# A decoder layer on eight cores: squares of a head's own and rope part added before the norm sums, one chunk of the attention output turned earlier, the opening reordered

### What is the reference?

```python
x = x + attn(layernorm(x))
x = x + ffn(layernorm(x))

# attn(h)
q = (rmsnorm(h @ q_a_w) @ q_b_w).reshape(B, T, 16, 192)
kv_raw = h @ kv_a_w                       # 512 latent + 16 * 64 rope
kv = (rmsnorm(kv_raw[..., :512]) @ kv_b_w).reshape(B, T, 16, 256)
k = concatenate([kv[..., :128], kv_raw[..., 512:].reshape(B, T, 16, 64)], -1)
v = kv[..., 128:]
scores = where(causal, q @ k.T / sqrt(192), lowest)
attn = softmax(scores) @ v                # per head
return attn.reshape(B, T, 2048) @ o_w

# ffn(h)
sc = h @ Wr.T                             # 32 experts
m = one_hot of the two highest of sc, summed
g = softmax(sc) * m; g = g / (g.sum() + 1e-8)
out = sum over s of g[s] * (h @ U[s]) @ V[s]          # rank 16 each
return out * (0.9 + 0.2 * (g @ sigmoid(attr @ Wa)))
```

### What does the change do?

The squares of the own part and the rope part are written as float32 and added by VectorE before the norm sums, so nk and nq are 4 products each in place of 8. For the queries the rope part lies in one half of the partitions; the sum is made there, and the other half is copied. The attn_spill turn of chunk 0 (heads 0 to 14) goes to a place of its own and is issued in head 14, ahead of the x loads for the output stage; ua and va are loaded in quarters once it has landed. The second norm of chunk 0 and its turn are made in the last head. In the opening x comes first in the queue, ScalarE loads its table early and normalizes chunks 0 to 2, the turns of chunks 0 to 3 have PSUM banks of their own, and the product for the expert attributes is made later. Chunks 12 to 15 of h are turned by the DMA queue and not by TensorE.

```diff
--- before.py
+++ after.py
@@ -100,13 +100,10 @@
 
 (S_MEAN, S_VAR, S_VARR, S_T0, S_RSTD, S_MEAN1, S_VAR1, S_VARR1, S_T01, S_RSTD1, S_NEGM1, S_ZR,
  S_S2G, S_DEN, S_REC, S_GA, S_F0, S_F1, S_F2) = range(19)
-S_P1 = 20
-S_NM = 25
-S_MB = 26
-TR_AT = ((5, 7, 9, 10), (4, 6, 8, 10), (4, 6, 8, 10), ())
+TR_AT = ((5, 7, 9, 10), (4, 6, 8, 10), (), ())
 LN_AT = ((0, 2, 4, 8), (0, 2, 4, 6), (0, 2, 4, 6), ())
 
-SEMS = ("const", "ident", "set_rdy", "h1_mb", "h1_rdy", "small", "awb_pe", "aw_act", "x_in0", "x_in1", "x_in2", "x_in3",
+SEMS = ("const", "ident", "set_rdy", "eps", "ha_mb", "ha_rdy", "small", "awb_pe", "aw_act", "x_in0", "x_in1", "x_in2", "x_in3",
         "w_in0", "w_in1", "w_in2", "w_in3", "w_in4", "w_in5", "w_in6", "w_in7", "w_in8", "w_in9",
         "w_in10", "w_in11", "w_in12", "w_in13", "ln_var", "ln_log", "ln_rstd", "h_rdy", "t_pe",
         "t_ev", "a_pe", "a_ev", "ks_rdy", "ks_pe", "rk_log", "rk_rdy", "kvl_ev", "kr_st0", "kr_st1",
...
@@ -164,15 +161,15 @@
     v = [("v", h, t) for t in range(4)]
     nk, nq = [("nk", h, 0)], [("nq", h, 0)]
     if h == 0:
-        order = kn + v[:2] + qr + nk + qn + v[2:3] + nq + v[3:]
+        order = kn + v[:1] + qr + nk + qn + v[1:2] + nq + v[2:]
     elif h == NH - 1:
         order = qn + kn[:2] + nq + kn[2:] + v[:1] + nk + v[1:]
     elif qr:
         order = qr[:1] + kn + qr[1:] + nk + qn + v[:1] + nq + v[1:]
     else:
         order = kn + qn[:1] + nk + qn[1:] + v[:1] + nq + v[1:]
-    size = {"kn": (4, 216), "qn": (12, 216), "qr": (12, 216), "v": (16, 57), "nk": (8, 110),
-            "nq": (8, 110)}
+    size = {"kn": (4, 216), "qn": (12, 216), "qr": (12, 216), "v": (16, 57), "nk": (4, 110),
+            "nq": (4, 110)}
     return [(kind, at, t, *size[kind]) for kind, at, t in order]
 
 
@@ -189,7 +186,7 @@
 def sq_done(h, kind):
 
     first = "nq" if h == NH - 1 else "nk"
-    return 14 * h + (14 if kind != first else 8 if first == "nq" else 6)
+    return 8 * h + (4 if kind == first else 8)
 
 
 def fill_table(h):
@@ -249,6 +246,10 @@
     return A_OW + 2048 * k if k < 14 else O_AW0 + 2048 * (k - 14)
 
 
+def at_base(c):
+    return P_H2 if c == 0 else P_AT[c % NA]
+
+
 def build():
     nc = bass.Bass("TRN2", target_bir_lowering=False)
 
@@ -333,17 +334,21 @@
 
 
         def ln_at(c):
-            return S_P1 if c == 1 else 5 * (c % 2)
+            return 5 * c if c < 4 else 5 * (c % 2)
+
+        def tr_bank(c, half):
+            return 2 * c + half if c < 4 else 6 + half
 
         def wait_h(e, c):
-            if c == 1:
-                e.wait_ge(S["h1_rdy"], 1)
+            if c < 3:
+                e.wait_ge(S["ha_rdy"], c + 1)
             else:
-                e.wait_ge(S["h_rdy"], max(c, 1))
+                e.wait_ge(S["h_rdy"], c - 2)
 
         def sync_program(e):
+            sync_load_xa(e, 0)
             e.dma_start(B(O_ID, 128), ident_h).then_inc(S["ident"], 16)
-            for c in range(4):
+            for c in range(1, 4):
                 sync_load_xa(e, c)
             e.dma_start(B(O_KEEP, 128), keep_h).then_inc(S["const"], 16)
             e.dma_start(F(F_QLN, 12), qln).then_inc(S["const"], 16)
@@ -362,6 +367,8 @@
                         for c in (4 * g + 4 + r, 4 * g + 5 + r):
                             wait_h(e, c - 4)
                             sync_load_xa(e, c)
+                    if g == 2 and r % 2 == 0:
+                        sync_turn_h(e, 12 + r // 2)
                     e.wait_ge(S["a_ev"], 12 * g + 4 + r + 1)
                     e.dma_start(kr_spill[128 * r:128 * r + 128, 512 * g:512 * g + 512],
                                 B(P1_KRS + 512 * (n % NK), 512)).then_inc(S[f"kr_st{n % NK}"], 16)
@@ -379,11 +386,12 @@
                     sync_store_at(e, h, qg)
                     if h == NH - 2 and qg == 1:
                         e.wait_ge(S["pj_ev"], G_BASE[NH - 1] + 4)
+                        e.wait_ge(S["at_st2"], 16 * 19)
+                        sync_turn(e, 0, 0, 15, "at_pre")
                         sync_load_xr(e, 0)
                         sync_load_xr(e, 1)
             e.wait_ge(S["pj_ev"], G_BASE[NH])
             e.wait_ge(S["s_pe"], NS * (NH - 1))
-            sync_turn(e, 0, 0, 15, "at_pre")
             sync_load_xr(e, 2)
             sync_store_at(e, NH - 1, 0)
             e.wait_ge(S["at_st0"], 16 * 21)
@@ -392,8 +400,10 @@
             sync_load_xr(e, 3)
             sync_load_at(e, 2)
             sync_load_at(e, 3)
-            for qg in range(1, 4):
-                sync_store_at(e, NH - 1, qg)
+            sync_store_at(e, NH - 1, 1)
+            sync_store_at(e, NH - 1, 2)
+            sync_turn_h2(e, 0)
+            sync_store_at(e, NH - 1, 3)
             e.wait_ge(S["at_ev"], 4 * NH)
             sync_load_xr(e, 4)
             sync_load_xr(e, 5)
@@ -414,7 +424,7 @@
                 if i + NA < NTC:
                     e.wait_ge(S["o_pe"], 4 * (i + 1))
                     sync_load_at(e, i + NA)
-                if i < NTC - 1:
+                if 1 <= i < NTC - 1:
                     sync_turn_h2(e, i)
                 if i >= 2 and i - 2 + NX < NTC:
                     c = i - 2
@@ -427,6 +437,14 @@
         def sync_load_xa(e, c):
             e.dma_start(XA(c), x[128 * c:128 * (c + 1), :]).then_inc(S[f"x_in{c % 4}"], 16)
 
+        def sync_turn_h(e, c):
+
+            wait_h(e, c)
+            g, i = divmod(c, 4)
+            dst = B(HT(g, 0), 8192).rearrange("p (f t) -> p f t", t=512)[
+                :, :, 128 * i:128 * i + 128]
+            e.dma_start_transpose(dst, B(HB(c), 2048)).then_inc(S[f"ht_in{c % 2}"], 16)
+
         def sync_load_kr(e, h):
 
             b = h % 2
...
@@ -497,9 +515,14 @@
                             S["mask_rdy"], 1)
                     if h == NH - 2 and n == 24:
                         e.wait_ge(S["pj_pe"], G_BASE[NH - 1] + 4)
-                        e.dma_start(B(P_UA, 8192), ua).then_inc(S["wu"], 16)
+                        e.wait_ge(S["at_pre"], 16)
+                        for q in range(4):
+                            e.dma_start(B(P_UA + 2048 * q, 2048),
+                                        ua[:, 2048 * q:2048 * q + 2048]).then_inc(S["wu"], 16)
                         e.dma_start(B(P_WR, 512), wrt).then_inc(S["wrt"], 16)
-                        e.dma_start(B(P_VA, 8192), va).then_inc(S["wv"], 16)
+                        for q in range(4):
+                            e.dma_start(B(P_VA + 2048 * q, 2048),
+                                        va[:, 2048 * q:2048 * q + 2048]).then_inc(S["wv"], 16)
 
         def pool_load_wab(e, w):
             s = w_slot(w)
@@ -518,11 +541,7 @@
 
 
         def tensor_program(e):
-            e.wait_ge(S["small"], 32)
-            e.matmul(PB(7, 0, NE), B(O_WAB, 128, 0, NE), B(O_ATTRB, NE, 0, NE),
-                     start=True, stop=True).then_inc(S["awb_pe"], 1)
             e.wait_ge(S["ident"], 16)
-            e.wait_ge(S["aw_act"], 1)
             for c in range(4):
                 pe_tr(e, c)
             for g in range(4):
@@ -536,9 +555,13 @@
                                  skip_group_check=True).then_inc(S["ks_pe"], 1)
                     if b in TR_AT[g]:
                         pe_tr(e, 4 * g + 4 + TR_AT[g].index(b))
+            e.wait_ge(S["small"], 32)
+            e.matmul(PB(7, 0, NE), B(O_WAB, 128, 0, NE), B(O_ATTRB, NE, 0, NE),
+                     start=True, stop=True, skip_group_check=True).then_inc(S["awb_pe"], 1)
             for b in range(12):
                 for g in range(4):
                     pe_first(e, 48 + 4 * b + g, g, 12 + b)
+            e.wait_ge(S["aw_act"], 1)
 
             for num, (kind, whose, part, size, _) in enumerate(GROUPS[0]):
                 pe_proj(e, num, kind, whose, part, 0, size, size)
@@ -570,10 +593,10 @@
 
             wait_h(e, c)
             for half in range(2):
-                if c >= 1:
+                if c >= 4:
                     e.wait_ge(S["t_ev"], 2 * (c - 1) + half + 1)
                 for k in range(8):
-                    m = e.transpose(PBH(6 + half, 128 * k, 128),
+                    m = e.transpose(PBH(tr_bank(c, half), 128 * k, 128),
                                     B(HB(c) + 1024 * half + 128 * k, 128), B(O_ID, 128))
                 m.then_inc(S["t_pe"], 1)
 
@@ -583,8 +606,11 @@
                 e.wait_ge(S["a_ev"], n - NBA + 1)
             if g == 0:
                 e.wait_ge(S[f"w_in{w_slot(w)}"], 16 * w_round(w))
-            if w == 0:
+            if w == 0 and g < 3:
                 e.wait_ge(S["t_ev"], 8 * (g + 1))
+            elif w == 0:
+                e.wait_ge(S["ht_in0"], 32)
+                e.wait_ge(S["ht_in1"], 32)
             s = O_W + 2048 * w_slot(w)
             for k in range(16):
                 m = e.matmul(PB(n % NBA), B(s + 128 * k, 128), B(HT(g, k), 512),
...
@@ -708,7 +734,7 @@
                 e.wait_ge(S["at_in0"], 16)
             if g >= 2 and k == 0:
                 e.wait_ge(S["x2_ev"], g - 1)
```

(133 more changed lines are left out.)

### What did one profiled run look like?

One profiled execution on the slowest core, in us unless ns is written; L12 is line 12 of the kernel. 1 busy time (PEld: TensorE's weight loads), 2 busy tenths in 40 slices (PEclk: granted clock), 3 DMA queues, 4 the chain that ended last, 5 costly groups with the idle time before them and its releaser, 6 DMA issues.

```text
span 1515.7 us, 28619 instructions; the slowest of 8 cores (1508.6 to 1515.7 us)
## 1 busy us (share of the span) xinstructions
PE 1449.0 (96%) x9817; PEld 770.4 (51%) x9817; DVE 701.6 (46%) x1439; ACT 530.1 (35%) x934; POOL 162.8 (11%) x348
## 2 busy tenths in 40 slices
PE   3999999999899999999999999999949899999998
PEld 2444444444455566556655565665535344444443
DVE  4654223333544544444534445444422455555555
ACT  3323311111155555555555555555535000000001
POOL 2000000000212111121210212111201000000000
PEclk9999999999999999999999999999979999999999
DMA  9954361000872220122211222202394565566423
GB/s 220 214 162 133 59 112 29 1 0 1 139 119 47 36 47 18 33 46 40 47 26 21 50 37 46 36 12 39 90 175 85 111 142 144 134 165 164 126 70 100
DMA packets 124296, 124.21 MB, mean 82 GB/s; under 512 B 101888, under 2 KB 106112, under 8 KB 117888
## 3 DMA queue, kind: packets, MB, share of 16 engines
q1 hardware_dynamic: 112112, 83.45, 21.1%
q0 software_dynamic: 12048, 38.94, 17.1%
HBM read 115.70 MB, written 29.36 MB: 96 GB/s over the span
## 4 chain that ended last, share of the span: by engine, by line
PE 88%; DMA 6%; DVE 2%; issue 1%; ACT 1%; DVEq 1%; SPq 1%; another core or an unknown queue 0%; POOL 0%; ACTq 0%; POOLq 0%
PE PS L590 17%; PE PS L788 16%; PE PS L725 13%; PE PS L834 8%; PE PS L810 8%; PE PS L812 8%; PE PS L664 4%; PE PS L755 4%; PE PS L777 4%; PE PS L782 4%; DMA AB<-x 2%; DMA AB<-wab 2%; DMA AB<-attn_spill 1%; PE PS L793 1%; PE PS L711 1%
## 5 line engine op out<-in xcount | busy, mean ns | idle before, releaser
L1236 ACT ACTIVATE AB<-PS,AF 128x512 bf16<-128x512 f32 (+3 forms) x640 | 396.5, 623 | 350.6 <-PE PS L812 334.1
L590 PE MATMUL PS<-AB 128*128 128x512 bf16 x1536 | 337.2, 381 | 1.3 <-DVE AB L911 1.3
L788 PE MATMUL PS<-AB 128*128 128x512 bf16 x1152 | 311.6, 379 | 1.2 <-DVE AB L1063 0.6
L590 PEld LDWEIGHTS PS<-AB 128*128 128x128 bf16 x1536 | 150.5, 98 | 182.1 <-issue 5.7
L834 PEld LDWEIGHTS PS<-AB 128*128 128x128 bf16 x2176 | 167.2, 98 | 128.7 <-issue 20.0
L834 PE MATMUL PS<-AB 128*128 128x129 bf16 x2176 | 228.4, 220 | 0.8 <-POOL AB L496 0.8
L810 PE MATMUL PS<-AB 128*128 128x512 bf16 (+3 forms) x640 | 222.5, 348 | 2.4 <-ACT AB L1236 2.3
L812 PE MATMUL PS<-AB 128*128 128x512 bf16 (+3 forms) x640 | 222.6, 348 | 0.0
L725 PE MATMUL PS<-AB 128*128 128x512 bf16 x960 | 218.3, 379 | 0.0
L1070 DVE TENSOR_TENSOR AB<-PS,AB 128x512 bf16<-128x512 f32 x96 | 66.4, 691 | 258.0 <-PE PS L788 258.0
L496 POOL TENSOR_TENSOR AB<-AB 128x128 bf16<-128x128 bf16 x256 | 114.0, 451 | 614.9 <-ACT AB L1236 614.1
(11 more groups left out here) (105 smaller groups left out, 1076.3 us busy)
## 6 DMA issues: line engine op xcount, KB each, us to landing
AB<-x SPq DMA_DIRECT2D x32, 1024.0 KB, 8.4
out<-AB SPq DMA_DIRECT2D x15, 1024.0 KB, 5.3
AB<-wab POOLq DMA_DIRECT2D x24, 512.0 KB, 13.6
AB<-ow POOLq DMA_DIRECT2D x16, 512.0 KB, 22.0
attn_spill<-AB SPq DMA_DIRECT2D x64, 128.0 KB, 2.2
AB<-qbn POOLq DMA_DIRECT2D x16, 384.0 KB, 9.4
AB<-kvb POOLq DMA_DIRECT2D x16, 256.0 KB, 7.4
kr_spill<-AB SPq DMA_DIRECT2D x32, 128.0 KB, 4.6
```

The costliest lines, as they stand in the source:

```text
L590: m = e.matmul(PB(n % NBA), B(s + 128 * k, 128), B(HT(g, k), 512), start=(k == 0), stop=(k == 15), skip_group_check=True)
L788: m = e.matmul(PB(bank), B(w + 128 * k, 128), QLAT(part, k), start=(k == 0), stop=(k == size - 1), skip_group_check=True)
L1236: e.activation(B(A_P + 512 * (st % NP) + o, w), PB(st % 2, o, w), ACT.Exp, bias=F(F_NB + h % 2, 1), scale=SCALE).then_inc(S["exp_act"], 1)
```

### What were the times without the change?

| | before |
|---|---|
| time of the profiled execution | 1517.2 us |
| span in the profile, slowest core | 1515.7 us |
| lowest of the timed runs | 1517.58 us |
| TensorE (PE) busy | 1449.0 us, 96% of the span |
| VectorE (DVE) busy | 701.6 us, 46% |
| ScalarE (ACT) busy | 530.1 us, 35% |
| GpSimd (POOL) busy | 162.8 us, 11% |
| PE's share of the chain that ended last | 88% |
| PE busy tenths, slices from 1061 to 1213 us | 9, 4, 9, 8 |
| granted TensorE clock, the same slices | 0.9, 0.9, 0.7, 0.9 |
| granted clock from 1180 to 1215 us | 0.90 |
| first product of the first stage (L590) starts | 31.82 us |
| DMA share of the 16 engines, 60 to 100 us | 0.95 |

### What was predicted before the run?

TensorE was taken to bound the kernel nearly everywhere. Gains of 49 us (24 idle time, 8 clock, 10 norm products, 5 transposes, 2 opening) less 19 us of waits for VectorE gave 30 us: 1517 to 1487 us, range 1464 to 1515 us.

### What happened to the run time?

The edit cost 3.1% of the run time.

The change makes the kernel slower: 1564 us (1562.9 to 1564.6) against 1516.5 us. The ratio is 1.0314, 95% interval 1.0301 to 1.0326. The forecast was 1487 us.

What follows compares the result with a forecast made beforehand.

Steps and rivals of the forecast that it cites:

- 1 us a head, 19 us lost: TensorE waiting for a PSUM bank and the last squares before nq: 15 us in 15 heads, 4 us in head 0.
- strongest case on the other side: Waits of 3 us a head, 45 us, and 6 us in head 0, plus a few from queue turns: 1523 us.
- slower by over 2%: Outcome given chance 0.03, against 0.50 for faster by over 2% and 0.47 for within 2%.
- The price of a kn part on VectorE: About 2.7 us with its eviction, while TensorE brings a kn part in about 1.7 us, with two PSUM banks between.
- The gains, forecast as 49 us: Sum of idle time, clock, norm products, transposes and opening, before the 19 us lost to VectorE.
- Halved norm products: Half of the 256 norm products, 19.7 us busy, taken from TensorE: 10 us.
- The turn of the attention output: Last head's first output products wait 18.5 us for turned attn_spill; moved ahead of loads, part of about 24 us back.
- The second norm of chunk 0 and its turn in the last head: Removes the 6.3 us wait for the first turned h2 chunk, part of about 24 us back.
- The clock: Lowered granted clock behind the first gap and around the second, up to 11 and 3.5 us: 8 us back.
- The opening: Starts perhaps 2 us earlier, since it stays bound by the arrival of x.
- 64 turns less for TensorE: 64 of the 256 transposes, 20.7 us busy, taken from TensorE: 5 us.

### Why was the prediction wrong?

**The main cause.** The float32 squares and their sum on VectorE cost 63 us: put alone into the kernel before, they took it from 1514.9 to about 1578 us. With the old squares put back and all the rest of the change kept, cores that had no stretch of lowered clock ended at a median of 1496.0 us, against 1560.0 us: 64 us. TensorE, which bounds the kernel, stood idle for 70 us until VectorE had finished squares or emptied a PSUM bank: 32.8 us at the banks of the kn parts and 37.0 us ahead of the norm products.

**The step that failed: "1 us a head, 19 us lost".** The forecast reckoned 1 us of waits in each of 15 heads and 4 us in head 0. It had the right mechanism, TensorE waiting for PSUM banks and for the last squares, and the size was off by more than three. Measured, a head went from 46.26 to 50.16 us, 3.9 us net of the saved products, which is 58.5 us for 15 heads if the last ones are like the 14 measured, and head 0's projections cost 8.7 us more: 67 us, of which shorter waits elsewhere took some back. What the forecast named as its strongest case on the other side, 3 us a head and 1523 us, was nearer but still too small, and its chance of 0.03 for "slower by over 2%" was far too low.

**Why the size was off.** The price of a kn part on VectorE was good: 2.7 us forecast, 2.8 us by the four instructions, 2.8 to 3.0 us from one eviction to the next, and 3.6 us once, where the scaling of a finished output block (0.17 and 0.69 us) comes between. The forecast had these 2.7 us against 1.7 us of TensorE's work, so by its own figures VectorE falls 4 us behind over four parts; it let 1 us a head come through without working that out. What it did not look at is where VectorE already stood. Over the span it was 46% busy, but in the burst of four kn parts it waited only 0.35 us in 7.4 us; the change makes this burst 12.3 us long. Of nearly 5 us of new work, two PSUM banks and the products that follow hid a part and left 2.7 us of waits, 0.8 us of them ahead of nk, which the forecast did not name. The rest of a head's loss came at nq, where a last qn part went from two 445 ns squares to four instructions that take 2.5 us, with only one v part of TensorE's work in between (1.32 us of wait at 566.56 us). In head 0 three waits of 1.3 to 1.7 us and one of 4.7 us were also followed by granted clocks of 0.57 (382 to 390 us) and 0.58 (416 to 420 us), where TensorE was busy for 6.66 and 3.17 us: an estimate of 4 us of full-speed work, which the forecast had no term for.

**What shows that it is time and not form.** With the squares kept as bfloat16, the same instructions, drains and products, the mean of a square fell from 722 and 687 to 449 and 420 ns, that of the sum from 693 to 455 ns, and 51 of the 63 us were back. The other 12 us go with what is still more than before, the sum and the copy. The Trainium skill, page "VectorE: DVE Perf Modes", section "What auto-detection actually checks", has the doubled rate of a two-input operation only where every tensor is of 16 bits; by that rule a float32 output alone costs it, and the traces agree (445 to 722 ns with the same bfloat16 inputs). The forecast priced the squares by a float32 sum of 681 ns, nearly this figure, so the price of one operation was not the fault.

**The two kinds of wait are separate.** With nk one part and nq two parts later, the waits ahead of the norm products fell from 37.0 to 7.7 us and those for banks stayed at 32.9 us. But only 13.2 us came back: 14 us of new waits, short and once a head, appeared elsewhere, 10 us of them between the scores and ScalarE. At 1552.7 us that kernel was still far slower than the one before.

**The gains, forecast as 49 us.** About 20 us were measured. The rest of the change, without the halved norm products, was forecast as 39 us and gave 15 us (median of the cores without lowered clock 1510.9 to 1496.0 us). With the products halved at no cost to VectorE (one bfloat16 square a part, the rope part left out), the kernel took 1494.5 us against 1514.9 us. Term by term:

- Halved norm products, 10 us forecast: 19.7 us busy became 13.0 us, and without any cost on VectorE the kernel was 4.7 us faster in the stretch of 14 heads and head 0. The busy time does not halve with the count of products. That the four products of a quarter each run beside one another fits the rows (256 products of 384 ns in 19.7 us), but no run isolates it as the reason.
- The turn of the attention output, about 18 us: on core 0 the wait went from 15.0 to 2.9 us. The queue instruction of the turn took 12.54 us before and 1.53 us when issued ahead of the loads. But part of the 12 us is only due to the slow heads, which leave the transfers more time: with the heads not held up (the kernel of 1494.5 us) TensorE still waited 8.3 to 10.3 us on the eight cores, against 15.0 to 18.5 us before, so about half came back. What it waits for now is the part of the last head. On core 0 after the change the store of its first block was issued 3.5 us behind an x load and took 13.0 us to land, against 2.0 us before, and the part of the turn behind it had to wait for that.
- The second norm of chunk 0 and its turn in the last head, 6 us: the 4.2 us wait is gone, but another took its place. ScalarE now waits 2.05 us for VectorE's figures of this norm before it makes the last exponentials of the last head; GpSimd masks them after that, and TensorE waits 3.50 us ahead of the last product with v, where it waited 0.45 us before. About 1 us is left of the gain.

```profile
1219.09 0.20 ACT L1341 ACTIVATE AF<-AF 128x1 f32<-128x1 f32 x1 [2.05 <-DVE AF L1054]
```

```profile
1221.47 0.22 PE L858 MATMUL PS<-AB 128*128 128x129 bf16 x1 [3.50 <-POOL AB L514]
```

- The clock, 8 us: nothing came back. The table of the kernel before has its 0.7 one slice too late, and the forecast read it there, as lying over a slice with TensorE 9 tenths busy. It lies over the gap itself, as core 2 before shows (busy us of TensorE first behind the length, granted clock third from the end):

```profile
1099.00:1137.00 38.00, 18.95 (x182) 12.23 (x180) 9.19 (x23) 11.49 (x22) 3.40 (x8) 0.73 0.96 172
1137.00:1175.00 38.00, 37.02 (x272) 21.05 (x271) 10.50 (x19) 22.25 (x37) 5.11 (x12) 1.00 0.43 85
```

  On core 0 the lowered clock met 5.86 us of TensorE's work at 0.60 (1126 to 1132 us) and 6.00 us at 0.55 (1180 to 1186 us): an estimate of 5 us of full-speed work in all, so 8 us were not there to be had. After the change the shorter waits have their own low stretches in this part (4.10 us of work at 0.72 from 1156 us, 3.66 us at 0.57 from 1198 us, 4.00 us at 0.57 from 1222 us), by the same estimate 4.4 us.
- The opening, 2 us: the first product started 4.2 us earlier (28.1 against 32.3 us), and at 76 us both kernels stood at the same product to within half a microsecond, the changed one behind. The gain was given back in full, most of it in one wait of 3.3 us for a latent square at 53.5 us. The DMA share is 0.95 to 0.98 up to 100 us in both kernels, so the data is not likely to have come earlier; no run tests that.
- 64 turns less for TensorE, 5 us: 2.8 us were seen at the end of the first stage.

Put together, the square part with its halved products was forecast to lose 9 us (19 less 10) and lost 63; the rest was forecast to gain 39 us and gained 15. The first error is 54 of the 77 us between 1487 and 1564 us, and it is the one that turned the sign.

### What carries over to other kernels?

Before work is moved to an engine with a low busy share, look at its timeline in the stretch where the work falls: VectorE at 46% of the span had 0.35 us of slack in the 7.4 us that mattered. With only two buffers between two engines, a burst of more than two items soon runs at the pace of the consumer's chain for one item, so price chain against pace for the burst and not for the average. And price the removed work by how it runs (256 norm products of 384 ns were 19.7 us, not 98 us): a saving of 5 to 7 us on TensorE did not pay for some 200 us more on VectorE at points where the one waits for the other. A wait that is removed at the end of a stage should be sized with the stages ahead of it as fast as they will be: behind slow heads the turned block seemed to come almost in time, behind fast ones TensorE still waited 8 to 10 us for it.

### What did the runs show of the hardware?

- A tensor_tensor of VectorE with bfloat16 inputs and a float32 output takes the time of a float32 one: 687 to 722 ns for 128x512, against 420 to 449 ns with a bfloat16 output. A cast of 64x512 from float32 took 460 ns and the bfloat16 copy 328 ns, on half the partitions.
- The turn of a chunk from DRAM held the queue for 12.54 us when 2048 KB of ua, as much of va and two x chunks were under way, and for 1.53 us when it was issued ahead of them.
